# Query and key projection by three 128-column products, and one-hot tables laid out contiguously per tile, in an attention and mixture-of-experts kernel

## What was changed

It has two independent parts. The 192 query and 192 key channels are reordered on the host into three blocks of 128 columns: queries 0 to 127, keys 0 to 127, and one block with the last 64 of both. The scores are contracted over 128 and 64 channels (65 with the row of the bias) where it was 97 and 96. ScalarE scales the queries in two operations instead of one. In the second part the one-hot tables are laid out so that each product reads adjacent values, the tables on GpSimd are made in fewer steps (one of them on VectorE from another), the slot products come one place later in their group, and the splits of expert 0's weights come earlier.

```diff
-TABLE_STEPS = 3 * SPREAD + 1 + 10
+TABLE_STEPS = 3 * SPREAD + 1 + 2 + GROUP
...
-        owned = sb("owned", [128, SETS, SE, HI])
+        owned = sb("owned", [128, SETS, HI, SE])
...
-        qT = [sb(f"qT{p}", [HC + 1, KC, TT], scope=att) for p in range(2)]
-        kT = [sb(f"kT{p}", [HC, TT], scope=att) for p in range(2)]
-        ks = [sb(f"ks{p}", [HC + 1, KC, HEADS, TT], scope=att) for p in range(2)]
+        qT = [sb(f"qT{p}", [MAIN, 2, TT], scope=att) for p in range(2)]
+        kT = [sb(f"kT{p}", [REM, TT], scope=att) for p in range(2)]
+        ks = [sb(f"ks{p}", [MAIN, 2, HEADS, TT], scope=att) for p in range(2)]
...
-        hot_hi = sb("hot_hi", [TT, EXPERTS, HI, TILES], BF16, hot)
-        hot_lo = sb("hot_lo", [TT, EXPERTS, LO, TILES], BF16, hot)
+        hot_hi = sb("hot_hi", [TT, SETS, TILES, HI, SE], BF16, hot)
+        hot_lo = sb("hot_lo", [TT, SETS, TILES, LO, SE], BF16, hot)
...
-                    pool.tensor_tensor(ks[p][0:HC, 1], kT[p][:].unsqueeze(1).to_broadcast([HC, HEADS, TT]),
-                                       mix_in[:, 1, :].unsqueeze(2).to_broadcast([HC, HEADS, TT]),
+                    pool.tensor_tensor(ks[p][0:REM, 1], kT[p][:].unsqueeze(1).to_broadcast([REM, HEADS, TT]),
+                                       mix_in[0:REM, 1, :].unsqueeze(2).to_broadcast([REM, HEADS, TT]),
                                        ALU.mult).then_inc(ks1_ready, 1)
...
-                    nc.scalar.copy(kT[p][:], ps_qk[:, 3, :]).then_inc(k_ready, 1)
+                    nc.scalar.copy(kT[p][:], ps_qk[REM:MAIN, 2, :]).then_inc(k_ready, 1)
                     count_ge(act, s_mm, 2 * upto(t, -2))
-                    nc.scalar.mul(qT[p][0:HC], ps_qk[:, 0:2, :], float(HD) ** -0.5).then_inc(q_ready, 1)
+                    nc.scalar.mul(qT[p][:, 0], ps_qk[:, 0, :], float(HD) ** -0.5)
+                    nc.scalar.mul(qT[p][0:REM, 1], ps_qk[0:REM, 2, :], float(HD) ** -0.5).then_inc(q_ready, 1)
...
-                dve.tensor_tensor(ks[p][0:HC, 0], ps_qk[:, 2, :].unsqueeze(1).to_broadcast([HC, HEADS, TT]),
-                                  mix_in[:, 0, :].unsqueeze(2).to_broadcast([HC, HEADS, TT]),
+                dve.tensor_tensor(ks[p][:, 0], ps_qk[:, 1, :].unsqueeze(1).to_broadcast([MAIN, HEADS, TT]),
+                                  mix_in[:, 0, :].unsqueeze(2).to_broadcast([MAIN, HEADS, TT]),
                                   ALU.mult).then_inc(ks0_ready, 1)
...
                 for l in range(2 * k, 2 * k + 2):
-                    dve.tensor_scalar(hot_lo[:, :, l, :], pos_lo[:].rearrange("p (e t) -> p e t", e=EXPERTS),
+                    dve.tensor_scalar(hot_lo[:, :, :, l, :],
+                                      pos_lo[:].rearrange("p (s t e) -> p s t e", s=SETS, e=SE),
                                       float(l), None, ALU.is_equal)
...
             def first_weights(k):
                 if k == 0:
+                    split_low(0, 0, 0)
+                    split_low(0, 0, 1)
                     dve.wait_ge(idx_mm, 1)
...
-                if k % 2 == 1:
-                    split_low(0, 0, k // 2)
+                if k in (1, 3):
+                    split_low(0, 0, 2 + k // 2)
...
-                        (qT[p][0:HC + 1, 0, rows], ks[p][0:HC + 1, 0, g0:g0 + HALF, keys]),
-                        (qT[p][0:HC, 1, rows], ks[p][0:HC, 1, g0:g0 + HALF, keys])])
+                        (qT[p][:, 0, rows], ks[p][:, 0, g0:g0 + HALF, keys]),
+                        (qT[p][0:REM + 1, 1, rows], ks[p][0:REM + 1, 1, g0:g0 + HALF, keys])])
...
-                    for a in range(4):
-                        cols = slice(a * HC, (a + 1) * HC)
+                    for a in range(3):
+                        cols = slice(a * MAIN, (a + 1) * MAIN)
...
                 for t in range(TILES):
                     ins = nc.tensor.matmul(ps_x[0][:, c * SE * HI:(c + 1) * SE * HI],
-                                           hot_lo[:, which, :, t].rearrange("p e l -> p (e l)"),
-                                           hot_hi[:, which, :, t].rearrange("p e h -> p (e h)"),
+                                           hot_lo[:, c, t].rearrange("p l e -> p (l e)"),
+                                           hot_hi[:, c, t].rearrange("p h e -> p (h e)"),
                                            start=(t == 0), stop=(t == TILES - 1))
...
             def slot_ids(k):
-                if k == 0:
+                if k == 1:
...
-                            rows = in_part[:, :, a:a + 1].to_broadcast([128, SE, GROUP])
+                            rows = up_to[:, :, a, GROUP - 1:GROUP].to_broadcast([128, SE, GROUP])
```

More of the change, by code:

```diff
@@ L145, in audio_tower @@
         own = sb("own", [128, SE])
-        in_part = sb("in_part", [128, SE, PARTS])
         up_to = sb("up_to", [128, SE, PARTS, GROUP])
-        owned = sb("owned", [128, SETS, SE, HI])
+        owned = sb("owned", [128, SETS, HI, SE])
         here = sb("here", [128, SETS, 2 * PARTS - 1, HI])
@@ L158, in audio_tower @@
         w_qkv_sb = sb("w_qkv_sb", [HC + 1, KC, 3 * C], scope=att)
-        mix_in = sb("mix_in", [HC, KC, HEADS], scope=att)
-        bl_row = sb("bl_row", [HC + 1, HEADS], scope=att)
+        mix_in = sb("mix_in", [MAIN, 2, HEADS], scope=att)
+        bl_row = sb("bl_row", [REM + 1, HEADS], scope=att)
         minus_half = sb("minus_half", [TT, 1], scope=att)
@@ L233, in audio_tower @@
         ps_pt_both = pair[1][0:VR, :, 0:3 * SP_].rearrange("p b (a n) -> p b a n", a=3)
-        ps_qk = bank[4][0:HC, 0:4 * TT].rearrange("p (a n) -> p a n", a=4)
+        ps_qk = bank[4][0:MAIN, 0:3 * TT].rearrange("p (a n) -> p a n", a=3)
         ps_v, ps_v1 = (bank[5][0:VR, s * C:(s + 1) * C] for s in range(SEQS))
@@ L505, in compaction_tables @@
             def compaction_tables(n):
[L507 to L510, removed]
-                else:
[L512 to L521, removed]
+                if n < 2:
+                    ins = pool.memset((up_to, here)[n][:], 0.0)
+                else:
+                    r = n - 2
+                    ins = pool.affine_select(out=up_to[:, :, :, r:], in_=up_to[:, :, :, r:], compare_op=ALU.not_equal,
+                                             fill=1.0, base=-r * SE, channel_multiplier=1,
+                                             pattern=[[-1, SE], [-GROUP * SE, PARTS], [0, GROUP - r]])
                 ins.then_inc(const_pool, 1)
@@ L643, in _ @@
         def _(act):
[L645 to L648, removed]
+            for k, first, last in ((0, 0, MAIN), (1, MAIN, C)):
+                heads = slice(first // HD, last // HD)
+                act.dma_start(mix_in[0:last - first, k, :], w_l[heads, :].unsqueeze(1)
+                              .to_broadcast([(last - first) // HD, HD, HEADS])).then_inc(mix_in_loaded, 16)
+            act.dma_start(bl_row[REM:REM + 1, :], b_l).then_inc(mix_in_loaded, 16)
             act.wait_ge(const_pool, CONSTS)
@@ L845, in scaled_keys @@
                     dve.wait_ge(mix_in_loaded, 16 * (KC + 1))
-                    dve.tensor_copy(ks[p][HC:HC + 1, 0], bl_row[HC:HC + 1, :].unsqueeze(2)
+                    dve.tensor_copy(ks[p][REM:REM + 1, 1], bl_row[REM:REM + 1, :].unsqueeze(2)
                                     .to_broadcast([1, HEADS, TT]))
@@ L860, in _ @@
                 dve.memset(hnT[p][:, :, :, WIN + 1:SECOND], 0.0).then_inc(const_dve, 1)
-                dve.memset(qT[p][HC:HC + 1, 0], 1.0).then_inc(const_dve, 1)
+                dve.memset(qT[p][REM:REM + 1, 1], 1.0).then_inc(const_dve, 1)
                 dve.memset(oT[p][HC:HC + 1, 0], 1.0).then_inc(const_dve, 1)
@@ L1046, in _ @@
             dve.wait_ge(const_pool, CONSTS + TABLE_STEPS)
+            dve.tensor_reduce(own[:], up_to[:, :, :, GROUP - 1], AX.X, ALU.add).then_inc(owned_seq, 1)
             dve.tensor_scalar(above[:], score[:], thr[:], 0.0, ALU.is_gt, ALU.add,
@@ L1080, in route @@
                     dve.wait_ge(posT_mm, 1)
-                    dve.tensor_copy(pos[:].rearrange("p (e t) -> p e t", e=EXPERTS),
-                                    ps_x[1][0:TT, :].rearrange("p (t e) -> p e t", e=EXPERTS)
+                    dve.tensor_copy(pos[:].rearrange("p (s t e) -> p s t e", s=SETS, e=SE),
+                                    ps_x[1][0:TT, :].rearrange("p (t s e) -> p s t e", s=SETS, e=SE)
                                     ).then_inc(route_seq, 1)
@@ L1093, in one_hot @@
                 for l in range(2 * k, 2 * k + 2):
-                    dve.tensor_scalar(hot_lo[:, :, l, :], pos_lo[:].rearrange("p (e t) -> p e t", e=EXPERTS),
+                    dve.tensor_scalar(hot_lo[:, :, :, l, :],
+                                      pos_lo[:].rearrange("p (s t e) -> p s t e", s=SETS, e=SE),
                                       float(l), None, ALU.is_equal)
                 for h in range(4 * k, min(4 * k + 4, HI)):
-                    ins = dve.tensor_scalar(hot_hi[:, :, h, :], pos_hi[:].rearrange("p (e t) -> p e t", e=EXPERTS),
```

(25 more changed lines are left out.)

## What the kernel has to compute

```python
    def _L0_attn_ref(x, w_qkv, b_qkv, w_l, b_l, w_w, b_w, w_proj, b_proj):
        ...
        qkv = (x @ w_qkv + b_qkv).reshape(Bq, Nq, 3, H, D).transpose(2, 0, 3, 1, 4)
        q, k, v = (qkv[0] * SCALE, qkv[1], qkv[2])
        attn = jnp.einsum('bhnd,bhmd->bhnm', q, k)
        attn = jnp.einsum('bhnm,hg->bgnm', attn, w_l) + b_l[None, :, None, None]
        attn = jax.nn.softmax(attn, axis=-1)
        ...
    def _L0_ffn_ref(hidden_states, gate_weight, Wg, Wu, Wd, Ws_g, Ws_u, Ws_d):
        ...
        topk_score, topk_ids = jax.lax.top_k(scores.T, capacity)
        xg = x[topk_ids]
        gate = jax.nn.silu(jnp.einsum('ecd,efd->ecf', xg, Wg))
        up = jnp.einsum('ecd,efd->ecf', xg, Wu)
        out = jnp.einsum('ecf,edf->ecd', gate * up, Wd)
        ...
```

## Baseline

| what | value |
|---|---|
| time, median of 3 runs | 934.42 us (933.37 to 935.08) |
| the profiled execution's own time | 934.28 us |
| its span | 932.5 us |
| busy: PE / DVE / POOL / ACT | 875.8 / 651.4 / 477.0 / 422.9 us |
| PE busy, 40 to 350 us (attention) | 304.72 of 310 us, granted clock 0.98 |
| PE busy, 514 to 542 us (histogram) | 28.00 of 28 us, granted clock 0.59 |
| granted clock, 542 to 552 us | 0.50 |
| granted clock, 552 to 564 us | 0.81 |
| PE busy, 586 to 880 us (experts) | 294.00 of 294 us, granted clock 0.99 |

### One profiled run, no edit

The page is one execution under the profiler, slowest core; times in us unless marked ns, Lnnn a source line. Parts: engine busy times, 40 slices in busy tenths (PEclk is TensorE's granted clock), DMA queues, the critical chain, the costliest instruction groups (busy, mean ns, idle before and its releaser), DMA issues.

```text
span 932.5 us, 16407 instructions
## 1 busy us (share of the span) xinstructions
PE 875.8 (94%) x5092; PEld 660.2 (71%) x5092; DVE 651.4 (70%) x1376; ACT 422.9 (45%) x1226; POOL 477.0 (51%) x395
## 2 busy tenths in 40 slices
PE   3899999999999999798999999899999999999993
PEld 3466767777667666455656366788888899888883
DVE  2578887788888888726767024878887788887861
ACT  1346666666666666521111013455555555455530
POOL 3456666666666667600000023277776777667744
PEclk9899999999999999999999659899999999999996
DMA  3431111111111110000010006466666655566522
GB/s 83 112 84 44 47 44 44 44 44 43 44 43 45 43 44 27 11 12 25 21 29 25 9 10 153 112 133 166 148 142 151 138 134 134 133 128 151 110 21 26
DMA packets 71696, 68.87 MB, mean 74 GB/s; under 512 B 35342, under 2 KB 59663, under 8 KB 71632
## 3 DMA queue, kind: packets, MB, share of 16 engines
q1 hardware_dynamic: 30466, 55.08, 21.3%
q0 software_dynamic: 40960, 12.99, 9.9%
q10 hardware_dynamic: 206, 0.01, 0.0%
HBM read 55.08 MB, written 12.44 MB: 72 GB/s over the span
## 4 chain that ended last, share of the span: by engine, by line
PE 74%; DVE 10%; issue 5%; POOL 4%; DMA 3%; ACT 2%; POOLq 1%; SPq 0%; DVEq 0%; ACTq 0%
PE bank L1253 52%; PE bank L1554 7%; DVE ks L851 4%; PE bank L1556 3%; PE bank L1495 3%; DVE prob L927 2%; PE bank L1399 2%; DMA raw_in<-in_w_rem 1%; PE bank L1377 1%; PE bank L1507 1%; PE bank L1307 1%; PE bank L1391 1%; DVE ssum L921 1%; POOL out_h L618 1%; PE bank L1386 1%
## 5 line engine op out<-in xcount | busy, mean ns | idle before, releaser
L618 POOL DMA_INDIRECT out_h<-base,idx_s x64 | 143.3, 2240 | 81.9 <-DVE base L1182 45.0
L783 ACT ACTIVATE silu<-bank 128x496 f32<-128x496 f32 x96 | 56.0, 585 | 133.5 <-PE bank L1253 133.2
L1554 PE MATMUL bank<-w_down,act_hi 128*124 128x384 f32 x384 | 111.5, 360 | 2.2 <-DVE act_lo L1197 2.2
L1190 DVE TENSOR_TENSOR act_sh<-silu,bank 128x496 f32<-128x496 f32 x96 | 64.2, 670 | 61.8 <-PE bank L1253 52.3
L599 POOL DMA_INDIRECT xg<-rows_scratch,idx_g x64 | 84.8, 1325 | 32.2 <-issue 28.8
L1253 PE MATMUL bank<-ks,qT 97*64 97x372 f32 (+3 forms) x512 | 99.5, 510 | 1.2 <-POOL ks L570 0.7
L1556 PE MATMUL bank<-w_down,act_lo 128*124 128x192 f32 x384 | 97.1, 253 | 0.0
L592 POOL COPY idx_g<-idx_all 124x4 int32 (+1 forms) x16 | 16.0, 999 | 150.1 <-DVE idx_all L1148 136.5
L570 POOL TENSOR_TENSOR ks<-kT,mix_in 96x1488 f32<-96x1488 f32 x32 | 85.6, 2674 | 0.5 <-ACT kT L688 0.5
L1253 PE MATMUL bank<-x_hi,w_hi 128*128 128x496 f32 x192 | 76.6, 399 | 4.3 <-DVE act_sh L1190 4.3
L851 DVE TENSOR_TENSOR ks<-bank,mix_in 96x1488 f32<-96x1488 f32 x32 | 54.5, 1704 | 35.8 <-ACT qT L690 35.8
(11 more groups left out here) (171 smaller groups left out, 1917.8 us busy)
## 6 DMA issues: line engine op xcount, KB each, us to landing
raw_in<-in_w_main SPq DMA_DIRECT2D x16, 768.0 KB, 5.5
raw_in<-in_w_rem SPq DMA_DIRECT2D x32, 384.0 KB, 7.3
raw_down<-in_wd SPq DMA_DIRECT2D x16, 576.0 KB, 4.9
xT_in<-in_xT SPq DMA_DIRECT2D x32, 186.0 KB
xp_in<-in_xp SPq DMA_DIRECT2D x32, 186.0 KB
rows_scratch<-row SPq DMA_DIRECT2D x32, 100.8 KB
out_h<-base SPq DMA_DIRECT2D x8, 372.0 KB
xg<-rows_scratch,idx_g POOLq DMA_INDIRECT x64, 4.1
```

The costliest lines, as they stand in the source:

```text
L618: pool.indirect_dma_start(out=out_rows, out_offset=bass.IndirectOffsetOnAxis(ap=idx_s[p][:, j:j + 1].bitcast(U32), axis=0), in_=yo[p][:, j ...
L783: nc.scalar.activation(silu[f % 2][:], ps_g[f % 2][:, 0:CAP], ACT.Silu).then_inc(silu_ready, 1)
L1190: dve.tensor_tensor(act_full[f % 2], silu[f % 2][:], ps_u[f % 2][:, 0:CAP], ALU.mult).then_inc(act_ready, 1)
L1554: nc.tensor.matmul(ps_y[j % 2][0:SLOTS, 0:2 * C], act_hi[p][:, f, slots], w_down[p][:, f].rearrange("p a c -> p (a c)"), start=(f == 0), s ...
```

## Forecast, written ahead of the run

The prediction took TensorE as nearly always busy in attention and the histogram as limited by reading operands 64 bytes apart. Its terms, 6.5 + 20.5 + 6.5 + 4.5 = 38 us, gave 896 us, range 887 to 908.

## Measured

Change in run time: -2.6%.

The changed kernel takes 909.32 us (908.54 to 912.12, 4 runs) against 933.89 us before, measured beside it: a ratio of 0.9743, 95% interval 0.9717 to 0.9769, 24.6 us less. The forecast was 896 us, 887 to 908.

A forecast was written before the change was run, and what follows sets the result against it.

The forecast's parts named there:

- 6.5 us in attention: Attention tiles: shorter projection products, less ScalarE's longer query step, save 0.2 us a tile over 32 tiles, 6.5 us.
- 20.5 in the histogram: The 64 histogram products: with contiguous operands each costs about 0.11 us instead of 0.43, saving 20.5 us.
- 6.5 in the stretch behind it: Slot and shared products before expert 0: at full instead of halved clock they win about 6.5 us.
- 4.5 at experts 0 and 1: Earlier weight splits start expert 1's load sooner; of the 4.30 us gap and slow products after it, 4.5 us.
- the risk that the forecast named: One-hot writes of eight adjacent values could lose VectorE's fast rate, which would eat part of the gain.
- The rival: One-hot operations take 0.67 us, histogram rate stays, longer ACT step costs 0.14 us a tile: about 960 us; slower, chance 0.03.

## Looking back

### Why the prediction was wrong on the size

The forecast was faster, 896 us, from four terms: 6.5 us in attention, 20.5 in the histogram, 6.5 in the stretch behind it, 4.5 at experts 0 and 1. The direction and the main cause were right. Measured were 909.32 us, 24.6 less than before, and the missing 13 us lie in the first and the third term. In the profiled executions, whose spans differ by 22.2 us, the four terms came to 0.5 us (attention up to the histogram), 20.7 us, a loss of 1.0 us (and of another 1.9 us from the row transposes to expert 0's first product) and 4.1 us.

**The main cause of the gain is the layout of the one-hot tables.** The 64 histogram products took 27.46 us with neighbouring operand values 64 bytes apart and 6.78 us with adjacent ones, 0.43 against 0.106 us each. With the old layout alone put back into the changed kernel the histogram took 27.46 us again and the kernel 933.1 us, against 933.0 for the kernel before: without the layout nothing of the gain is left. The forecast term of 20.5 us measured 20.7. The Trainium skill, Advanced Engine Details and Errata, section Memory Cachelines, says that SBUF reads at full rate only while successive accesses stay in a line of 16 bytes. The trace agrees with that rule: with 64 bytes between values a product took four times as long. Which of the two operands sets it was not tried.

**VectorE's writes of eight adjacent values**, the risk that the forecast named, cost nothing: four high-part operations took 0.89 us before and 0.89 to 0.90 us after.

**The stretch from the histogram to expert 0's rows was to shrink by 6.5 us, and grew by 1.0** (24.51 to 25.48 us). The step that failed is that it counted TensorE's work alone. That work did run at full clock, granted 1.00 from 514 to 528 us where it had been 0.50 from 542 to 552 us, and without waits the stretch would be 17.5 us, 7.0 less. But it ends at the transposes of the gathered rows, and the gather hangs on the slot indices. The indices came 6.9 us behind the histogram instead of 10.0, and from them to the transposes it was 13.05 us even with no weight load beside the gather. That path is 20.0 us, so the stretch could win 4.5 us at most. Before, the slow clock kept TensorE busy until the rows were there; now TensorE was early and waited 7.96 us. Of this the gather's own length makes 2.5 to 3.1 us. The other 5 are the change's own doing: the earlier weight splits, from which the forecast hoped to gain, let the load of expert 1's weights go out at 532.47 us, in the middle of the gather (529.71 to 536.3 us). With that load cut to 16 columns the wait was 3.13 us and the kernel took 904.87 us; with it held until the rows had landed the wait was 2.45 us and the kernel took 908.39 us. Behind the wait the clock was halved for a time, and the next stretch took 6.71 us where it had taken 4.86; with the wait at 2.45 us it took 4.64.

**At experts 0 and 1 4.5 us were forecast and 4.1 measured** (14.45 to 11.82 us from expert 0's first product to its fifth block, and 22.68 to 21.23 us from there to the row transposes of expert 2): the 13.58 us wait for the load is off the chain, TensorE's gap fell from 4.30 to 1.70 us, and the slow products behind it are gone. The number came out, but the forecast's reason, that the earlier splits start the load sooner, is not shown. With the load held back until the rows had landed it went out 0.05 us ahead of the transposes of expert 0's rows, where the kernel before had it 1.36 us ahead of them, and the gap was still 1.70 us. With the attention part alone, and the splits where they were, the gap was 2.37 us and the two stretches took 12.51 and 21.97 us, 2.65 of the 4.1 us less. What shortened the load in these runs stays open.

**Attention was to give 0.2 us a tile, 6.5 us, and gave about 2.** The attention part alone took 929.6 us against 933.0, a gain of 2.3 us (0.1 to 4.5). The projection was sized right: 1.95 to 1.60 us of products, and the usual period of 11.36 us became 11.09 us where no wait came in, 0.27 us less, about the 0.40 less the 0.14 for ScalarE's second operation. What failed is the slack on GpSimd. The forecast read 0.34 us between its key scaling and the scores in one tile and took most of that as free for every tile. Less of it was free: where the scores did wait, they started 0.20 to 0.22 us behind the end of the key scaling, so that tile had some 0.13 us to give. And GpSimd's work starts at the landing of the next input tile, which moves by several tenths from tile to tile (5.2 to 6.0 us behind the issue of the load in seven tiles before), so the shorter loop met it in about every second tile, with waits up to 0.96 us. The mean period fell by 0.08 us only, to 11.30. With a third of the key scaling left out every period but one was 11.08 to 11.10 us, and the 26 tiles took 5.4 us less. In the profile of the changed kernel the gain was 2.0 us when the threshold search began, and 0.5 us at the histogram: 1.2 us went where 24 products at the start of the search took 6.86 us instead of 5.64, with a granted clock of 0.81 instead of 0.89 from 425 to 440 us. That last step was seen in one profile and not tried.

**The rival**, a slower kernel at 960 us because the writes slow down, the product rate is not the layout's doing and the projection saves nothing, was wrong on all three counts: the writes kept their time, the layout set the rate, and the projection took 0.35 us less a tile.

### What to carry to other kernels

A product that reads its operands far apart shows as a busy TensorE: compare its time a column with that of other products before you call the stage bound by arithmetic. When one engine's stretch gets shorter, add up the other chain that ends at the same place (here indices, gather, landing) from the last common event, and count the smaller gain. A load that is released earlier may hit a transfer that somebody waits for: release it behind that one (here the stretch from the histogram to expert 2 became 7.6 us shorter in the trace). And take slack from the worst of many tiles, not from one, where a DMA landing is in the chain.

### What the runs showed of the hardware

- VectorE and GpSimd in each other's way: `row`, 124x192 f32 on VectorE, took 0.38 us with GpSimd idle and 2.10 us when it started 0.16 us behind a 2.15 us GpSimd operation; it ended 0.11 us behind it. With this in every tile the period was 11.94 us. The Trainium skill, SBUF — State Buffer, section Who interferes with whom, says that the two engines share a port pair that one holds for a whole instruction, and that some VectorE modes block on it. The trace agrees with the blocking; which mode the operation ran in it doesn't show. The kernel before pays the same in its last tiles, where GpSimd has no input to wait for (2.09 to 2.23 us in three tiles).
- A load of 1.5 MB issued in the middle of a gather of 496 rows made the last piece land 10.9 us after its issue; with the load held back it was 5.4 us, and with the load cut to 16 columns 6.1 us.
- The granted clock stayed at 1.00 through 64 bf16 products on adjacent operands, and its mean was 0.60 over the same products on strided ones, though TensorE counts as busy for all of it in both. The strided products took 0.43 us each at either clock: in the kernel before 10 to 11 of them fell into each 4.3 us, in the first stretch at 1.00 and in the next five at 0.50 to 0.51.
